# Six expert groups in flight, gathers ahead of accumulations, and the linear attention's weights loaded a stage earlier

**Trace summary.** One profiled execution on the slowest core, in us unless ns is written; L12 is line 12 of the kernel. 1 busy time (PEld: TensorE's weight loads), 2 busy tenths in 40 slices (PEclk: granted clock), 3 DMA queues, 4 the chain that ended last, 5 costly groups with the idle time before them and its releaser, 6 DMA issues. The chain is left out here.

```text
span 2185.0 us, 28216 instructions
## 1 busy us (share of the span) xinstructions
PE 1682.9 (77%) x11077; PEld 1104.2 (51%) x11077; DVE 1489.1 (68%) x2323; ACT 829.4 (38%) x1410; POOL 533.3 (24%) x378
## 2 busy tenths in 40 slices
PE   2688877787787872753388988889889898899777
PEld 1233333333233321543177777777777777778522
DVE  3677678777867736321778888888888888887232
ACT  0154544445354560100244434444334444343222
POOL 4001100110010110474223333333333233332000
PEclk9799998999999995755699999999999999999877
DMA  2515202110310001454000000000000000000000
GB/s 84 126 40 161 44 15 77 29 22 15 82 41 19 1 1 33 106 121 99 5 5 11 11 11 10 6 11 11 11 11 6 11 11 11 6 1 1 4 19 19
DMA packets 91728, 71.41 MB, mean 33 GB/s; under 512 B 26545, under 2 KB 84274, under 8 KB 89298
## 3 DMA queue, kind: packets, MB, share of 16 engines
q1 hardware_dynamic: 85458, 64.43, 11.2%
q0 software_dynamic: 6144, 5.25, 1.6%
HBM read 45.17 MB, written 24.30 MB: 32 GB/s over the span
## 5 line engine op out<-in xcount | busy, mean ns | idle before, releaser
L527 ACT ACTIVATE probs<-psS 128x512 f32<-128x512 f32 (+3 forms) x768 | 346.2, 492 | 356.1 <-PE psS L442 351.4
L567 DVE TENSOR_REDUCE row_max<-psD 128x1 f32<-128x128 f32 (+7 forms) x512 | 367.6, 753 | 129.0 <-PE psD L362 123.4
L1054 POOL TENSOR_TENSOR feat<-feat,den 128x2048 f32<-128x2048 f32 x64 | 231.8, 3622 | 645.1 <-DVE den L1340 645.1
L361 PE MATMUL psD<-k_stack,q_stack 127*128 127x512 bf16 (+3 forms) x768 | 226.2, 352 | 95.3 <-DVE row_max L567 66.3
L333 POOL TENSOR_SCALAR_AFFINE_SELECT probs<-probs 128x512 f32<-128x512 f32 x128 | 85.1, 665 | 707.7 <-ACT probs L527 707.7
L442 PE MATMUL psS<-q_stack,k_stack 128*128 128x512 bf16 (+3 forms) x768 | 244.3, 344 | 13.5 <-ACT probs L527 10.8
L1184 PE MATMUL psD<-v,atT 128*128 128x128 f32 x1024 | 193.9, 281 | 49.6 <-DVEq L1332 46.8
L1184 PEld LDWEIGHTS psD<-v,atT 128*128 128x128 f32 x1024 | 154.6, 194 | 70.3 <-DVEq L1332 52.5
L1235 ACT ACTIVATE feat<-feat 128x2048 f32<-128x2048 f32 x64 | 122.4, 1913 | 147.2 <-DVEq L1333 146.9
L1187 PE MATMUL psD<-state,qfT 128*128 128x128 f32 x896 | 173.2, 275 | 0.0
L457 PE MATMUL psO<-probs,v_aug 128*32 128x512 f32 (+3 forms) x1536 | 170.7, 517 | 1.0 <-POOL probs L333 0.9
(11 more groups left out here) (193 smaller groups left out, 2771.1 us busy)
## 6 DMA issues: line engine op xcount, KB each, us to landing
q_stack<-q_parts SPq DMA_DIRECT2D x48, 192.0 KB
k_stack<-k_parts SPq DMA_DIRECT2D x48, 192.0 KB
y_sums<-xe SPq DMA_DIRECT2D x16, 512.0 KB, 5.9
rows<-y_sums SPq DMA_DIRECT2D x128, 64.0 KB, 1.9
q_parts<-parts SPq DMA_DIRECT2D x4, 768.0 KB, 3.7
k_parts<-parts SPq DMA_DIRECT2D x4, 768.0 KB, 3.5
x_rows<-xe SPq DMA_DIRECT2D x4, 768.0 KB, 4.0
wg<-in_L_ffn_w_gate SPq DMA_DIRECT2D x16, 192.0 KB, 2.6
```

The costliest lines, as they stand in the source:

```text
L361: nc.tensor.matmul(ps[:, k0:k1], q, k_stack[0:P - 1, hd, k0:k1], start=True, stop=k1 < w)
L527: nc.scalar.activation(probs[:, n % (LAG + 1), j, 0:w], psS[:, (S_.pos - 1) % 3, 0:w], ACT.Exp, scale=SCALE).then_inc(exp_done, 1)
L567: d_done(nc.vector.reduce_max(row_max[:, i:i + 1], ps[:, 0:(qt + 1) * P], AX))
L1054: nc.gpsimd.tensor_tensor(f, f, den[:, t % 2, s].unsqueeze(2).broadcast_to([P, 2 * H1, FD]), ALU.mult).then_inc(scaled, 1)
```

**Timings so far.**

| what | before |
|---|---|
| time, median of 3 | 2186.36 us |
| profiled execution, time / span | 2186.7 / 2185.0 us |
| TensorE matmul busy | 1682.9 us (77%) |
| VectorE busy | 1489.1 us (68%) |
| ScalarE busy | 829.4 us (38%) |
| GpSimd busy | 533.3 us (24%) |
| HBM read / written | 45.17 MB / 24.30 MB |

**Reference program.**

```python
# x: (4, 1024, 128); all float32
x = x + L0_attn(layernorm(x))      # causal softmax attention, 16 heads of 8
# mixture of experts: 64 experts, top 8 of softmax(x @ router_w.T), room for 64 tokens each
idx = where(pos < 64, expert * 64 + pos, 64 * 64)          # pos: rank of the token in its expert
xb  = zeros(64 * 64 + 1, 128).at[idx].set(x[tok])          # the gather
y   = (silu(xb @ w_gate) * (xb @ w_up)) @ w_down           # per expert, 128 -> 96 -> 128
routed = segment_sum(y[idx] * weight, tok)                 # the accumulation
x = x + routed + (silu(x @ ws_gate) * (x @ ws_up)) @ ws_down
# linear attention, 16 heads of 64: features = softmax(+-(K @ q)), running sums over tokens
q, k, v = x @ Wq, x @ Wk, x @ Wv
qf, kf = feature_map(q, Kq), feature_map(k, Kk)
x = x + (einsum(qf, cumsum(kf * v)) / (einsum(qf, cumsum(kf)) + eps)) @ Wo
x = x + gelu(x @ U1 @ V1 + b1) @ U2 @ V2 + b2
```

**Modification.** The expert block gets six sets of buffers for its groups instead of four, so six groups are gathered and their weights loaded before the first result. In GpSimd's loop the next gather stands before the accumulation and not behind it. The six weight tiles of the linear attention are allocated outside the block, and their loads stand at the end of SyncE's list in the expert block, behind the weights of the last group.

```diff
+        sb = sb_in(whole)
+        H1, HD1, FD = Kq.shape
+        NJ = H1 * HD1 // P
+        wq = sb("wq", [P, H1 * HD1])
...
+        kk = sb("kk", [P, NJ, FD])
+        l_in = sem("l_in")
+
         with ExitStack() as ctx:
             sb = sb_in(ctx)
             EG = 4
             GROUP_SLOTS = EG * CAP
-            NB = 4
+            NB = 6
...
                         sp.dma_start(wd[:, k], w_down[e].rearrange("e f d -> f e d")).then_inc(group_in[k], 16)
+                    for to, of in ((wq, Wq1), (wk, Wk1), (wvv, Wv1)):
+                        sp.dma_start(to[:], of).then_inc(l_in, 16)
+                    sp.dma_start(wo[:], Wo1.rearrange("(j p) d -> p j d", p=P)).then_inc(l_in, 16)
+                    for to, of in ((kq, Kq), (kk, Kk)):
+                        sp.dma_start(to[:], of.rearrange("(j two) d f -> (two d) j f", two=2)).then_inc(l_in, 16)
...
                     for n in range(NB):
                         gather(n)
                     for n in range(NX):
-                        add_to_tokens(n)
                         if n + NB < NX:
                             gather(n + NB)
+                        add_to_tokens(n)
...
             with nc.Block() as block:
                 @block.sync
                 def _(sp):
-                    for to, of in ((wq, Wq1), (wk, Wk1), (wvv, Wv1)):
-                        sp.dma_start(to[:], of).then_inc(l_in, 16)
-                    sp.dma_start(wo[:], Wo1.rearrange("(j p) d -> p j d", p=P)).then_inc(l_in, 16)
-                    for to, of in ((kq, Kq), (kk, Kk)):
-                        sp.dma_start(to[:], of.rearrange("(j two) d f -> (two d) j f", two=2)).then_inc(l_in, 16)
                     for n in range(TT):
```

More of the change, by code:

```diff
@@ L748, in _ @@
                     batches(dve, begin, batch, ((D_, D_PER), (steps, DEPS1), (sq, 2)))
+        sb = sb_in(whole)
+        H1, HD1, FD = Kq.shape
+        NJ = H1 * HD1 // P
+        wq = sb("wq", [P, H1 * HD1])
+        wk = sb("wk", [P, H1 * HD1])
+        wvv = sb("wvv", [P, H1 * HD1])
+        wo = sb("wo", [P, NJ, D])
+        kq = sb("kq", [P, NJ, FD])
+        kk = sb("kk", [P, NJ, FD])
+        l_in = sem("l_in")
         with ExitStack() as ctx:
@@ L958, in build @@
             sb = sb_in(ctx)
-            H1, HD1, FD = Kq.shape
             DV = HD1 + 1
             HH = H1 // 2
-            NJ = H1 * HD1 // P
             AHEAD = 2
[L964 to L969, removed]
             wT = sb("wT", [P, NJ, P])
@@ L986, in build @@
             w_full, w_free = sem("w_full"), sem("w_free")
-            l_in, l_setup, ones_set = sem("l_in"), sem("l_setup"), sem("ones_set")
+            l_setup, ones_set = sem("l_setup"), sem("ones_set")
             gathered = [sem(f"gathered{k}") for k in range(2)]
```

**Forecast.** GpSimd's issue of gathers and accumulations was taken to pace the expert stage's second half, and late weights to delay the linear attention's opening: 2186.4 - 16.7 - 9.9 + 1.5 (weights' traffic) = 2161.3 us, range 2154 to 2171.

**Outcome.** Change in run time: -1.2%.

The changed kernel takes 2158.34 us, median of 4 runs (2157.29 to 2161.70), against 2185.52 us (2182.78 to 2186.76, 4 runs) before: a ratio of 0.9882 with a 95% interval of 0.9864 to 0.9900, 27.2 us between the medians. On another chip the same pair gave 0.9898 (0.9877 to 0.9919), 21.0 us between the medians. The time lies in the forecast range of 2154 to 2171 us and 2.7 us under its centre.

The account below looks back on a forecast made before the run.

Parts of the forecast that it names:

- The bound in the expert groups: Second half of the expert stage: GpSimd's 32 accumulations and 24 gathers take 93.9 us of 106.1 us, the rest waiting.
- 12.4 us of waits after the first result: Expert stage: GpSimd's waits for VectorE, 34.8 us less the first 22.4 us, should go.
- four gathers (5.5 us): Expert stage: with six buffers, four more gathers of 1.38 us fall into the idle 22.4 us before the first accumulation.
- the gathers first and the two more groups together: Expert stage: issuing gathers before accumulations, with two more groups in hand, should remove the 12.4 us of waits.
- The pace at the end: End of the expert stage: twelve accumulations without gathers between them pace at 2.0 us, giving back 1.2 us.
- The cost of the weights' traffic: Expert stage: transferring the next stage's weights there may hold up a few accumulations, 1.5 us taken off the gain.
- The opening of the linear attention: Start of the linear attention: with weights already there, the chain from TensorE's transposes to VectorE's first statistics moves ahead 9.9 us.
- The row sums: Start of the linear attention: loaded right at the opening, they should be ready within the preparation's 15.3 us.
- The path to no gain: Expert stage: accumulations land later under denser traffic, 2 us in each of 16 groups, 33 us, about 2193 us; slower: 0.02.

**Why the prediction was right.**

**The main cause.** The kernel got faster because GpSimd no longer waits for results between its indirect DMAs, and because TensorE no longer waits for weights at the opening of the linear attention. In the two traces the expert block fell from 147.57 to 133.42 us, and the opening up to VectorE's first statistics from 25.30 to 15.51 us: 23.9 of the 28.0 us between the spans. Both parts were also run apart: six groups in flight with the new order and late weights took 2169.97 us against 2183.95 us (ratio 0.9929, interval 0.9899 to 0.9958), the early weights alone 2177.68 us (0.9972, 0.9956 to 0.9989). By these ratios the parts give about 15.5 and 6.1 us.

**The bound in the expert groups was read rightly.** The prediction took GpSimd's issue of indirect DMAs as the pace, 1.38 us for a gather and 1.9 us for an accumulation, plus 12.4 us of waits after the first result, and let the waits go and four gathers (5.5 us) move into the idle time before it. After the change the only wait for VectorE is the first, 16.9 us. Without the early weights the expert block lost 15.45 us. That the forecast's 12.4 + 5.5 us, less 2.3 us for the slower pace at the end (below), come to 15.6 us is in part two errors that cancel. Each of the six waits holds the 0.30 us that stands before every issue and is already in the 1.9 us, so 1.8 of the 12.4 us are counted twice. And the kernel before lost 2.1 us to the slow pace at its own end, which the forecast did not count. With both put right the sum is 5.5 + 10.6 + 2.1 - 2.3 = 15.9 us.

**Two remedies for one wait.** The prediction named the gathers first and the two more groups together as what removes the waits. The runs show that either does it alone: with six sets of buffers and the old order the expert block took 131.53 us, with four sets and the new order 136.77 us, with both and late weights 132.12 us. The 5 us between the first two are the four gathers that only buffers can move. So no gain of the new order over six sets alone is seen. Why the order is enough is an estimate made ahead of its run: without the accumulations in it, the loop from one result over the gathers to the result two groups on takes 11.4 us, less than the 13.1 us that GpSimd needs to issue two groups. In the kernel before, with them in it, a wait came every two groups, 14.1 to 15.3 us apart. With the order alone 0.5 us of waiting was left behind the first result.

**The pace at the end was mis-sized.** For the last twelve accumulations, between which no gather stands, the prediction allowed 2.0 us each and 1.2 us in all. They came at 2.10 us without the early weights, 2.3 us in all, and at 2.08 and 2.13 us in two traces of the changed kernel. The accumulations go to two tensors in turn, and each waits for the one before it on its own. The changed kernel's from 966 us on took, from issue to landing (count, median):

```profile
y_sums<-ys,sum_row POOLq DMA_INDIRECT x12, 3.3
```

The next one on the tensor starts about 0.8 us behind the landing: 951.01 us for one issued at 942.25 us that took 8.0 us to land. An estimate from these two figures is 3.3 + 0.8 = 4.1 us per tensor, 2.05 us for each accumulation. With two gathers between the pairs an accumulation comes back to its tensor only after 6.5 us, and the waits seen there, away from the weights' loads, stay under 0.6 us.

**The cost of the weights' traffic was of the right kind and a little small.** The prediction took 1.5 us off the gain. The expert block with early weights took 133.42 and 135.12 us in two executions of the changed kernel, against 132.12 us without them: 1.3 and 3.0 us, seen as a wait of 2.48 us and of 3.18 us of one accumulation for the one before on its tensor. That it is traffic was shown with four sets of buffers, where it is larger: loads at the end of SyncE's list made the block 151.52 us, the same loads moved to the idle time before the first result left it at 147.26 us, against 147.57 us before, in one trace of each. The last group's gathers took 6.4 us from issue to landing in the first of these kernels and 2.7 us in the other two. In the changed kernel the gathers beside the loads took 6.2 us to land. But the result that hung on them was that of group 11, counted from 0, and GpSimd was then adding group 7; only the accumulation's wait is left. The DMA engines are busy for 0.94 of the 15 us around the loads in the changed kernel and for 0.45 at that point without them. The Trainium skill, page "DMA: Bandwidth & Descriptors", section "Issuing engines are not separate DMA queues", says that transfers started by different engines run on the same 16 DMA engines and interleave there. The traces agree: SyncE's loads delay the landing of GpSimd's transfers, from 2.7 to 6.4 us for a gather.

**The opening of the linear attention was right in size.** Forecast 9.9 us, measured 9.79 and 9.78 us in two traces. The row sums were ready in time, as expected: the first sum began 4.3 us into the stage, the statistics came at 15.5 us.

**What the centre owes to luck.** Predicted were 25.1 us; the stretches that the change touches gave 23.9 us in one execution and 22.2 us in the other. So the forecast asked 1.2 to 2.9 us too much of the change. The 27.2 us of the first comparison hold another 3 us that the change doesn't explain, and these brought the time back to the centre: its trace has an attention block of 864.59 us against 868.79 us, with nothing changed there. The same kernel, profiled again on another chip, took 868.19 us for it, and five kernels with parts of the change took 864.7 to 873.7 us, in no order with what they contained. On that other chip the medians differ by 21.0 us (ratio 0.9898, interval 0.9877 to 0.9919). About 22 to 24 us is the change's own; what makes the attention block vary stays open.

**The path to no gain.** The prediction's way to no gain was a wait of 2 us in each of 16 groups, accumulations held up by the one before: 32 us, which the prediction gives as 33 us beside a time of 2193 us that fits 32 us. One such wait of over 2 us appeared in each trace of the changed kernel, beside the weights' loads; the others were at most 1.6 us long.

**What to carry to other kernels.**

Where one engine issues both the loads that feed a pipeline and the stores that drain it, add up its issue times first: if they nearly fill the stretch, the gain is bounded by the waits between them plus what can be issued before the first result. More buffers or a better order may remove the same wait, so their gains don't add (in the expert block 16.0 and 10.8 us alone, 15.45 us together). A prefetch moved off one critical path should land in a stretch where nothing waits for small transfers: with four sets of buffers it cost 4.0 of its 9.8 us when it ran beside the gathers, and nothing that the trace shows when it ran in the idle stretch. With six sets it cost 1.3 to 3.0 us beside the gathers; six sets with the loads in the idle stretch were not tried.

**What was not expected of the hardware.**

The 2.6 MB of weights took the DMA engines from a busy share of 0.45 to 0.98 for 15 us, and with four sets of buffers TensorE then started on a gather's rows 5.35 us after the end of its issue, where it was 991.51 - 989.78 = 1.7 us in the kernel before. And the attention block, the same code in every kernel, varied between 864.6 and 873.7 us in eight traces; of the 18 runs of the kernel before on one chip the fastest, 2178.17 us, has a mean granted TensorE clock of 0.904 and the slowest, 2192.06 us, 0.894. What moves the clock was not tried.
